# Perceiver-like block in fp32 on one core: row maxima taken from two half-array products at a time, layer norms in two halves, and the next batch's diagonal of maxima written between the halves of the third chunk's low keys

**Profiler page.** How to read it: one execution, slowest core, us unless ns; L and a number is a source line. 1 busy time by engine, 2 the same in 40 slices (tenths; PEclk the granted TensorE clock), 3 DMA queues, 4 the chain that set the end, 5 groups by cost and what they waited for, 6 DMA issues and landing times.

```text
span 2071.1 us, 36874 instructions
## 1 busy us (share of the span) xinstructions
PE 1812.0 (87%) x12470; PEld 1363.0 (66%) x12470; DVE 1339.9 (65%) x2501; ACT 773.9 (37%) x1429; POOL 801.5 (39%) x559
## 2 busy tenths in 40 slices
PE   5999999999999999999999999667797779998582
PEld 3777777777777777777777777543544547776471
DVE  6776776776777777777777776658613665555504
ACT  3444544544544544544444454202210122221122
POOL 3435535545545545545544544216001000000574
PEclk9999999999999999999999999778899889999796
DMA  3221221221221221221221220330002000003296
GB/s 128 62 76 42 73 75 42 73 75 42 73 75 42 73 75 42 73 71 45 73 58 59 62 66 0 133 119 1 1 0 84 18 1 1 1 1 112 66 306 205
DMA packets 69194, 135.89 MB, mean 66 GB/s; under 512 B 14705, under 2 KB 30538, under 8 KB 68508
## 3 DMA queue, kind: packets, MB, share of 16 engines
q1 hardware_dynamic: 66076, 127.01, 20.8%
q0 software_dynamic: 3072, 8.26, 1.4%
HBM read 96.55 MB, written 12.58 MB: 53 GB/s over the span
## 4 chain that ended last, share of the span: by engine, by line
PE 68%; DVE 15%; issue 7%; ACT 3%; POOL 3%; DMA 2%; DVEq 0%; ACTq 0%; SPq 0%; POOLq 0%
PE psum L715 8%; PE psum L591 7%; PE psum L592 6%; PE psum L593 6%; PE psum L552 5%; PE psum L709 4%; PE psum L682 4%; PE psum L635 4%; PE psum L691 4%; PE psum L972 3%; DVE arena L1492 2%; PE psum L902 2%; DVE keys_parts L1532 2%; DVE arena L1503 2%; POOL arena L2076 2%
## 5 line engine op out<-in xcount | busy, mean ns | idle before, releaser
L2060 POOL TENSOR_TENSOR arena<-arena 128x1024 f32<-128x1024 f32 x144 | 349.4, 2426 | 136.6 <-ACT arena L1227 136.6
L1492 DVE TENSOR_REDUCE arena<-psum 128x1 f32<-128x512 f32 x400 | 269.7, 685 | 101.4 <-PE psum L635 96.9
L1214 ACT ACTIVATE arena<-arena 128x256 f32<-128x256 f32 (+1 forms) x209 | 87.3, 418 | 498.4 <-DVE arena L1550 498.4
L1227 ACT ACTIVATE arena<-psum 128x512 f32<-128x512 f32 (+1 forms) x416 | 224.9, 592 | 104.7 <-PE psum L691 96.9
L715 PE MATMUL psum<-arena 128*128 128x256 f32 (+1 forms) x832 | 235.2, 405 | 0.0
L635 PE MATMUL psum<-keys_parts,q_max 128*128 128x512 f32 (+1 forms) x528 | 198.7, 407 | 7.2 <-DVE arena L1492 6.8
L1532 DVE TENSOR_TENSOR keys_parts<-arena,keys_parts 64x512 fp32r<-64x512 f32 (+1 forms) x272 | 155.1, 570 | 67.5 <-ACT keys_parts L1177 63.5
L591 PE MATMUL psum<-w_hi,ctx_hi 128*128 128x512 f32 (+1 forms) x418 | 191.6, 458 | 3.0 <-ACT keys_parts L1177 3.0
L2049 POOL TENSOR_TENSOR arena<-arena 128x256 f32<-128x256 f32 (+1 forms) x176 | 129.6, 737 | 161.8 <-DVE arena L1555 160.2
L1975 POOL TENSOR_TENSOR rstd<-vareps,minus_half 128x8 f32<-128x8 f32 x6 | 9.9, 1648 | 454.1 <-DVE vareps L1409 454.1
L592 PE MATMUL psum<-w_lo,ctx_hi 128*128 128x512 f32 (+1 forms) x418 | 179.9, 430 | 0.0
(11 more groups left out here) (289 smaller groups left out, 3393.1 us busy)
## 6 DMA issues: line engine op xcount, KB each, us to landing
arena<-in_ctxT SPq DMA_DIRECT2D x48, 512.0 KB, 4.4
arena<-in_ctx SPq DMA_DIRECT2D x48, 512.0 KB, 4.2
keys_max<-keys_parts SPq DMA_DIRECT2D x96, 256.0 KB, 5.1
arena<-in_w_gu SPq DMA_DIRECT2D x16, 768.0 KB, 11.8
expert_rows<-after_loop SPq DMA_DIRECT2D x8, 768.0 KB, 9.9
arena<-in_w_dn SPq DMA_DIRECT2D x16, 384.0 KB, 10.5
arena<-expert_rows SPq DMA_DIRECT2D x8, 768.0 KB, 10.0
arena<-in_w_q SPq DMA_DIRECT2D x1, 2048.0 KB, 7.9
```

Of the source, the lines that this page charges most:

```text
L1227: nc.scalar.activation(PT[t % 2][0:n, c], sbank[0:n, c], ACT.Exp).then_inc(s["exp_done"], 1)
L1492: ins = nc.vector.tensor_reduce(maxq[:, u:u + 1, q], bank[:, 0:n], AX, ALU.max)
L2060: nc.gpsimd.tensor_tensor(accP[0:n], accP[0:n], PT[t % 2][0:n], ALU.add).then_inc(s["acc_done"], 1)
```

**Timings so far.**

| | before |
|---|---|
| median of 3 runs | 2073.2 us (2067.8 to 2076.74) |
| the profiled execution's own time | 2072.82 us |
| its span in the trace | 2071.1 us |
| TensorE (PE) busy | 1812.0 us (87%), 12470 matmuls |
| VectorE (DVE) busy | 1339.9 us (65%) |
| ScalarE (ACT) / GpSimd (POOL) busy | 773.9 us (37%) / 801.5 us (39%) |
| reductions of line 1492 (DVE) | 400, 685 ns each, 269.7 us |
| matmuls of line 635 (PE) | 528 records, 198.7 us busy |
| chain that ended last | PE 68%, DVE 15%, issue 7% |

**Computes.**

```python
# B, S, D = 16, 64, 256; T = 1601; 16 heads of 16; fp32
x = x + L0_xattn(layernorm(x), ctx_2048)      # softmax cross attention over T keys
x = x + L0_attn(layernorm(x))
x = x + L0_ffn(layernorm(x))
x = x + L1_xattn(layernorm(x), ctx_2048)      # linear cross attention over the same keys
x = x + L1_attn(layernorm(x))
x = x + L1_ffn(layernorm(x))                  # 64 experts, 6 for each token

def L0_xattn(query, kv):
    Q = query @ Wq.T + bq; K = kv @ Wk.T + bk; V = kv @ Wv.T + bv
    scores = einsum('bhsd,bhtd->bhst', Q, K) / 4
    attn = softmax(scores)                    # over t
    return (einsum('bhst,bhtd->bhsd', attn, V)) @ Wo.T + bo
```

**Change tried.** Three things are changed. First, for the three chunks of 512 keys a slot now fills both banks with two matmuls of 64 rows each, one in the upper and one in the lower half of the array: the unit `u` from the high keys in partitions 0 to 63 of group 2c, and the unit `u + 2` from the high keys in partitions 64 to 127 of group 2c + 1. The low keys no longer take part in the maxima. The number of VectorE's reductions and their size stay. Both banks must be free before a pair begins. Second, in five of six layer norms the statistics of a pair of token tiles follow right behind its residual add, the power is taken for four token tiles at a time, and the first four are normalized before the fourth add (after it in the third norm). Third, at the end of a batch VectorE writes the diagonal of the next batch between the two halves of the third chunk's low keys, where it came after both.

```diff
--- before.py
+++ after.py
@@ -493,21 +493,29 @@
         KEYS_AFTER = {4: 0, 8: 1}
 
 
-        AHEAD_UNITS = [("max", q, u) for q in range(2) for u in range(UNITS)] + ["diagA"]
-        SLOTS_OF = [[("max", 2, 0), ("max", 2, 1)],
-                    [None, None, ("max", 2, 2)],
-                    [("max", 2, 3), ("max", 2, 4), ("max", 2, 5)],
-                    [("max", 2, 6), ("max", 2, 7), ("max", 3, 0)],
+        PAIRED = (0, 1, 4, 5)
+
+        def names_in(slot):
+
+            if slot is None:
+                return []
+            return [slot, (slot[0], slot[1], slot[2] + 2)] if slot[0] in ("max", "next") and slot[1] < CQ - 1 else [slot]
+
+        AHEAD_UNITS = [name for q in range(2) for u in PAIRED for name in names_in(("max", q, u))] + ["diagA"]
+        SLOTS_OF = [[("max", 2, 0)],
+                    [None, None, ("max", 2, 1)],
+                    [("max", 2, 4)],
+                    [("max", 2, 5), None, ("max", 3, 0)],
                     [("max", 3, 4)],
                     [None, None, "diagB"],
-                    ["factor", ("next", 0, 0), ("next", 0, 1)],
-                    [("next", 0, 2), ("next", 0, 3), ("next", 0, 4)],
-                    [("next", 0, 5), ("next", 0, 6), ("next", 0, 7)],
-                    ["denA", ("next", 1, 0), ("next", 1, 1)],
-                    [("next", 1, 2), ("next", 1, 3)],
-                    [("next", 1, 4), ("next", 1, 5)],
-                    [("next", 1, 6), ("next", 1, 7)]]
-        BATCH_UNITS = [u for units in SLOTS_OF for u in units if u is not None] + ["diagA", "sums", "denB"]
+                    ["factor", ("next", 0, 0)],
+                    [("next", 0, 1), None, ("next", 0, 4)],
+                    [("next", 0, 5)],
+                    ["denA", ("next", 1, 0)],
+                    [("next", 1, 1)],
+                    [("next", 1, 4)],
+                    [("next", 1, 5)]]
+        BATCH_UNITS = [name for slots in SLOTS_OF for slot in slots for name in names_in(slot)] + ["diagA", "sums", "denB"]
         DIFF_AT = 5
         AHEAD, PER_BATCH = len(AHEAD_UNITS), len(BATCH_UNITS)
         assert PER_BATCH % 2 == 0
@@ -624,13 +632,22 @@
                 _, q, u = name
                 n = even(chunk_cols(q))
                 c = u // 4
-                pairs = [u] if q < CQ - 1 else range(u, u + 4)
                 if q == 0 and u == 0:
                     pe.wait_ge(s["qm_ready"], 1 + b + 1)
                 if u % 4 == 0:
                     pe.wait_ge(s["kz_ready"], 1 + 2 * CQ * b + 2 * q + c + 1)
+                if q < CQ - 1:
+                    both = names_in(name)
+                    bank_of_second = unit_bank(here, both[1])
+                    for half, bank in enumerate((bank_of(here, name), bank_of_second)):
+                        lines = slice(S * half, S * half + S)
+                        j = u % 4
+                        nc.tensor.matmul(bank[:, 0:n], q_max[lines, 2 * c + half, 2 * j:2 * j + 2, :].rearrange("p h q -> p (h q)"),
+                                         keys_parts[lines, 2 * c + half, 512 * q:512 * q + n], start=True, stop=True,
+                                         skip_group_check=True).then_inc(s["max_filled"], 1)
+                    return
                 bank = unit_bank(here, name)
-                for r, pair in enumerate(pairs):
+                for r, pair in enumerate(range(u, u + 4)):
                     g, j = pair // 2, pair % 2
                     mm = nc.tensor.matmul(bank[:, r * n:(r + 1) * n], q_max[:, g, 2 * j:2 * j + 2, :].rearrange("p h q -> p (h q)"),
                                           keys_parts[:, g, 512 * q:512 * q + n], start=(r == 0), stop=True, skip_group_check=True)
@@ -659,7 +676,7 @@
             keys(0, 0)
             for q in range(2):
                 keys(0, q + 1)
-                for u in range(UNITS):
+                for u in PAIRED:
                     scores_for_max(None, ("max", q, u), 0)
             keys(0, CQ - 1)
             values_keys1(0, 0)
@@ -1425,12 +1442,49 @@
 
             def add_to_x(name):
                 for j in range(NT // 2):
-                    n = f"{name} {j}"
-                    bank = V.take(n)
-                    dve.wait_ge(V.filled, V.full(n))
-                    xs = x[:, 2 * j:2 * j + 2, :].rearrange("p i d -> p (i d)")
-                    nc.vector.tensor_tensor(xs, bank, xs, ALU.add).then_inc(V.emptied, 1)
-                dve.wait_ge(V.emptied, V.empty(n))
+                    add_pair(name, j)
+                dve.wait_ge(V.emptied, V.empty(f"{name} {NT // 2 - 1}"))
+
+            def add_pair(name, j):
+                n = f"{name} {j}"
+                bank = V.take(n)
+                dve.wait_ge(V.filled, V.full(n))
+                xs = x[:, 2 * j:2 * j + 2, :].rearrange("p i d -> p (i d)")
+                nc.vector.tensor_tensor(xs, bank, xs, ALU.add).then_inc(V.emptied, 1)
+
+            def add_and_normalize(name, layer, first_half_at):
+
+                def add_with_stats(j):
+                    add_pair(name, j)
+                    dve.wait_ge(V.emptied, V.empty(f"{name} {j}"))
+                    for i in (2 * j, 2 * j + 1):
+                        last = vsteps.mark(nc.vector.bn_stats(stats[:, i, :], x[:, i, :]))
+                    return last
+
+                def variances(g, last):
+                    dve.wait_ge(vsteps.sem, last)
+                    for i in range(4 * g, 4 * g + 4):
+                        last = vsteps.mark(nc.vector.bn_aggr(meanvar[:, i, :], stats[:, i, :]))
+                    dve.wait_ge(vsteps.sem, last)
+                    nc.vector.tensor_scalar(vareps[:, 4 * g:4 * g + 4], meanvar[:, 4 * g:4 * g + 4, 1], LN_EPS, None,
+                                            ALU.add).then_inc(var_ready, 1)
+
+                def normalize(g):
+                    dve.wait_ge(rstd_ready, 1 + 2 * (layer - 1) + g + 1)
+                    for i in range(4 * g, 4 * g + 4):
+                        nc.vector.tensor_scalar(xn[:, i, :], x[:, i, :], meanvar[:, i, 0:1], rstd[:, i:i + 1],
+                                                ALU.subtract, ALU.mult).then_inc(xn_ready, 1)
+
+                add_with_stats(0)
+                variances(0, add_with_stats(1))
+                for j in (2, 3):
+                    if j == first_half_at:
+                        normalize(0)
+                    last = add_with_stats(j)
+                variances(1, last)
+                if first_half_at == 4:
+                    normalize(0)
+                normalize(1)
 
             dve.sem_inc(V.emptied, 4)
             for n in OF_VECTOR:
@@ -1521,11 +1575,11 @@
                 dve.wait_ge(s["mdiag_ready"], 1 + (1 if here is None else 2 * here + (2 if phase else 3)))
                 dve.sem_inc(s["max_done"], 1)
 
-            def keys_low(b, q):
+            def keys_low(b, q, halves=range(KC)):
 
                 n = even(chunk_cols(q))
                 at = slice(512 * q, 512 * q + n)
-                for c in range(KC):
+                for c in halves:
                     dve.wait_ge(s["kt_ready"], 1 + 2 * CQ * b + 2 * q + c + 1)
                     for u in range(2):
                         here, there = slice(S * u, S * u + S), slice(S - S * u, 2 * S - S * u)
@@ -1535,8 +1589,8 @@
 
             for q in range(2):
                 keys_low(0, q)
-                for u in range(UNITS):
-                    maximum(None, ("max", q, u))
+                for name in [name for u in PAIRED for name in names_in(("max", q, u))]:
+                    maximum(None, name)
             minus_maximum(0, 0, number(None, ("max", 1, UNITS - 1)))
             keys_low(0, 2)
             keys_low(0, 3)
@@ -1560,8 +1614,8 @@
                 den = rden[:].rearrange("p c k -> p (c k)")
                 outputs = onorm[:].rearrange("p c e q -> p (c e q)")
 
-                def units(names):
-                    for name in names:
+                def units(slots):
+                    for name in [name for slot in slots for name in names_in(slot)]:
                         if name == "diagB":
                             maxima_on_diagonal(b, "diagB", 1, 1 + 2 * CT * b)
                         elif name == "factor":
@@ -1586,8 +1640,9 @@
                 units(SLOTS_OF[CT - 1])
                 context_low(b + 1, CQ - 1)
                 minus_maximum(0, 8 * b + 8, number(b, ("next", 1, UNITS - 1)))
-                keys_low(b + 1, 2)
+                keys_low(b + 1, 2, [0])
                 maxima_on_diagonal(b, "diagA", 0, 1 + 2 * CT * (b + 1))
+                keys_low(b + 1, 2, [1])
 
                 dve.wait_ge(s["pvg_done"], 1 + CT * (b + 1))
                 nc.vector.tensor_tensor(outputs, obank[:, 0:D], factorT, ALU.mult).then_inc(s["ostep"], 1)
@@ -1621,10 +1676,7 @@
             for c in range(KC):
                 nc.vector.tensor_scalar(yT[:, c], yT[:, c], col("L0_xattn_bv", c), None, ALU.add).then_inc(yT_ready, 1)
             dve.wait_ge(bo_added, 1)
```

(35 more changed lines are left out.)

**Forecast.** TensorE was taken to bound the batch loop, with layer norms after it as VectorE and GpSimd chains. Pairs 38, banks and prologue -13, diagonal 3, clock 3 and norms 12 gave 43 us saved, so 2030 us, between 2005 and 2056.

**After the run.** The kernel now needs 1.9% more time.

The changed kernel takes 2115.93 us (median of 4 runs, 2114.77 to 2116.45) against 2072.69 us before. The ratio is 1.0193, with a 95% interval of 1.0156 to 1.0231: 1.9% slower, where 2% faster was forecast. The profiled execution has a span of 2114.0 us.

The account below looks back on a forecast made before the run.

Parts of the forecast that it names:

- A pair saves 0.2 us, 38 us in all: Batch loop: two 64-row matmuls run together, so each of 12 pairs saves about 0.2 us, 2.4 us a batch, 38 us.
- Waiting for both banks gives back 10 us: Batch loop: a pair wants both banks free, so TensorE's small wait for VectorE's reductions grows and gives back 10 us.
- The prologue loses 3 us: Prologue, where VectorE reduces without a pause: the pairs' need for both banks loses 3 us more.
- The diagonal's wait moves; 3 us, and 3 us for the clock: Batch end: the 19.2 us diagonal wait mostly moves to the last chunk's keys, credit 3 us; shorter low-clock pause, 3 us.
- The norms save 12 us: Layer norms after the loop: statistics hidden between adds and one power behind other work save about 2.5 us in each of five.
- The case against: Loop: halves don't overlap, banks cost 13 us, low clock 1 us a batch, norms save 12: 2090 us; slower had chance 0.03.

**Why the prediction was wrong.**

**What happened.** The kernel became 1.9% slower, 2115.9 us against 2072.7, where 2030 was forecast. The main cause is the pairs: with single units of 128 rows in their old slots and the other two changes kept, the kernel took 2063.5 us, 52.5 us less. The pairs cost this in two ways of about the same size. One is the array's change of form: with the same pairs in the same slots, but all 128 rows in each product, the kernel took 2087.4 us, 28.5 us less. The other is the place of two pairs: a pair needs both of the two banks, and two of twelve stood right behind the factor and the first denominator, which VectorE had still to read out of one of them. With those two pairs moved to the end of their tile's turn, the changed kernel took 2088.5 us, 27.4 us less, and with whole rows as well 2064.2 us, the time of single units. So the halves cost 28.5 or 24.3 us and the two places 23.2 or 27.4, by which of them is taken back first, and 0.8 us is left for the pairing itself.

Which of the two is larger these medians do not say, as the clock was not the same. With whole rows in the same slots four of seven executions were granted a mean clock of 0.935 to 0.942 and took 2085.6 to 2087.4 us, and three were granted 0.925 to 0.927 and took 2099.7 to 2101.6; all four of the changed kernel had 0.927 or 0.928. Batches of the loop with the same 3.4 us at a clock of 0.50 take 80.99 us in the changed kernel, 79.95 with whole rows, 79.54 with the two pairs moved and 77.95 with both. So at one clock the halves cost 17 to 25 us and the places 23 to 32, and the rest of the 28.5 us goes with the clock. Whether the halves themselves bring the lower clock about is open.

**"A pair saves 0.2 us, 38 us in all": the step that failed.** Half of the reading was right. Two products of 64 rows do run side by side: a pair holds the stream for 0.42 us, as long as one product of 64 rows alone. But the prediction took the cost of 0.064 us for a product of 64 rows from a run of 32 such products in a row, and set it into a stream where a pair stands alone between products of 128 rows. In that run of 32 each pair's weights load while the pair ahead of it streams. In the kernel they are no longer loaded ahead: the pair's load starts with the pair and its successor's with the successor. Into the pair it takes 0.33 us in place of 0.23, over it 0.42, and behind it 0.35: 0.64 us in all for a pair, where two whole units take 0.46. In place of 38 us won, the halves lost 28.5 (24.3 with the two pairs moved), a miss of 62 to 66 us. What supports that it is the change of form and no interference of two streams: with the kernel before, but each single unit cut to 64 rows and nothing beside it, the time rose to 2177.8 us (ratio 1.0516, 1.0464 to 1.0568), 0.25 us for each of 24 units in a batch.

**"Waiting for both banks gives back 10 us".** The direction was right, the size was not, and the place was not looked for. VectorE's maxima were hardly waited for in the loop; the waits were for the factor's bank (14.4 us) and the denominator's (9.2 us), two entries of the same ring that are no maxima. The move of two pairs shows their worth: 23.2 us with whole rows, 27.4 us with halves, where 10 were forecast.

**"The prologue loses 3 us".** It lost 9.2 us up to the first batch's last tile (138.8 us against 129.6), and 5.3 us with whole rows in the same pairs (134.9).

**"The diagonal's wait moves; 3 us, and 3 us for the clock".** The wait moved indeed: 19.3 us for the denominator's bank went away and the wait for the last chunk's keys grew from 10.1 to 32.5 us. A batch took 78.45 us without the move and 78.46 us with it, and the stretches at 0.50 of the clock were as long. The 6 us credited were 0.

**"The norms save 12 us".** The mechanism and its size were right up to the last stage: the wait for the norms fell from 63.0 to 46.9 us, and the stretch from the loop to the last stage became 12.1 us shorter. The kernel with the new norms alone took 2067.8 us, though (ratio 0.9988, 0.9957 to 1.0018), no difference that can be measured. Behind that point 8.7 us were given back: in the expert stage the granted clock came up, fell again to 0.50 (1.2 GHz) and 32 products took 5.3 us where they had taken 2.9. Each of six profiled kernels with the new norms shows this second stretch and neither of two without them; what in the shorter stages causes it is open.

**The case against.** The prediction named no gain from halves plus the banks' wait as the way to a slower kernel, at 2090 us, and gave it 3%. It put the blame on products that don't overlap. They overlap, and the loss came from the edges of the pairs and from two of their places.

The range of 2005 to 2056 us missed because its one large term had the wrong sign. Between the 43 us forecast as a gain and the 43 us lost lie 86 us: 66 are the halves, 10 the banks (13 us with the prologue forecast, 23.2 measured), and 9 the norms and the diagonal (18 us forecast, 8.7 measured with both). The trace of before had a hint that was not used: from a whole product to those of 32 columns the distance was 0.32 us and not 0.23, so an edge had a price already.

**What to carry to other kernels.**

Products in parts of the array pay in a long run of their own form, where a pair costs what one costs; a lone pair between whole-array products pays at its edges. Here it took 0.64 us of the stream and two whole products of 0.23 us took 0.46, so the edges cost more than the overlap could save. Price a form from a place of the trace where it stands between the neighbours that it will have. When side work is grouped, look at every entry of the shared banks and not only at those that are grouped: two pairs of twelve carried the whole cost of the grouping. And before a difference between two kernels is put down to an edit, compare the granted clock of their executions: here 28.5 us between two medians were about 15 us between executions at the same clock.

**What the runs showed of the hardware.**

- A product of 64 rows and 512 fp32r columns holds TensorE's stream for 0.42 us between whole-array products, alone or with a second one in the other half; a product of 128 rows holds it for 0.23 us. Among 32 products of 64 rows and 128 columns each took 0.064 us; there two halves start together and the next two 0.11 us later, the distance that single whole products of 128 columns have in a row.
- Over an edge between 64-row and 128-row products no weights were loaded ahead; between products of the same form the load started one product ahead, 0.23 us for whole products of 512 columns and 0.11 us in the run of half-array products.
- Of two batches with the same 5.2 us of waits, the one with 3.4 us at a granted clock of 0.50 took 1.2 us longer (79.96 us against 78.74).
- Behind stages that had become 12.1 us shorter the next one, which no edit touches, had another clock in each of six kernels: a second stretch at 0.50, 53.4 us for 512 products in place of 45.8, and 8.7 us lost from there to the end.
